# Small inputs ahead of the large matrices, and set-up work of VectorE behind the first layer norm, in a four-sequence transformer chain

## The edit

The loads of x, contexts, conditions, identity, columns and rows are issued in another order and from two queues: SyncE issues x of sequence 0, then the rows, the conditions and the rest; ScalarE issues the "early" matrices, identity and columns, and issues the other matrices only once the context of sequence 1 has landed. VectorE's set-up work becomes three steps of sequence 0 ("conds", "rows", "idents") in its string. The strings of all five engines and the tables of buffer homes are replaced by others, which interleave the same steps of the four sequences differently; only the first line of two of them is shown here. Nothing is computed in another way.

```diff
-    steps = norm(LN_L0) + [("l0_qkv",)] + [("products",)] * (s == 0)
+    steps = [("stats", LN_L0)] + [("conds",)] * (s == 0) + [("apply", LN_L0), ("turn", LN_L0)]
+    steps += [("rows",), ("idents",)] * (s == 0) + [("l0_qkv",)] + [("products",)] * (s == 0)
...
-DVE_STEPS = {"stats", "apply", "products", "l0_scores", "l0_normalise", "l0_router", "l0_router_norm", "l0_hidden", "l0_experts",
...
+DVE_STEPS = {"conds", "idents", "rows", "stats", "apply", "products", "l0_scores", "l0_normalise", "l0_router", "l0_router_norm", "l0_hidden", "l0_experts",
...
 ORDERS = {
     "pe":
-        "00121000201010001012100101012231020011312212110030300000203201032003000120011200031011212021310110313010222032"
...
+        "10101101011010211202011201201203212110302020320310113122323111101311120121100211110110000103100301213210010012"
...
     "dve":
-        "00121233000001111000022122101001011122120000332030003213311122211130130003222233232221000011000103233223233331"
...
+        "01010320230111100001011122020210110122202003303321111223111123300000000132111322222232330110110111012333232233"
...
             load_x(0)
+            sp.dma_start(rowf[0][:, :], ins["rows"]).then_inc(rows_loaded, 16)
             sp.dma_start(cond_all[:, :], ins["cond_all"]).then_inc(conds_loaded, 16)
-            sp.dma_start(ident[:, :], ins["ident"]).then_inc(ident_loaded, 16)
-            sp.dma_start(cols[:, :], ins["cols"]).then_inc(cols_loaded, 16)
-            sp.dma_start(rowf[0][:, :], ins["rows"]).then_inc(rows_loaded, 16)
             load_context(0)
...
             def max_turn(s, a, g):
                 key = (s, "maxT", a, g)
+                if a == A_L1:
+                    pe.wait_ge(ident_cast, 1)
...
-            pe.wait_ge(const_set, CONSTS + IDENTS)
+            pe.wait_ge(const_set, CONSTS)
...
-            load_matrices("early", "mod", "l0")
+            load_matrices("early")
+            act.dma_start(ident[:, :], ins["ident"]).then_inc(ident_loaded, 16)
+            act.dma_start(cols[:, :], ins["cols"]).then_inc(cols_loaded, 16)
             act.wait_ge(conds_loaded, 16)
             nc.scalar.activation(tanh_all[:, :], cond_all[:, :], ACT.Tanh, scale=0.5).then_inc(tanh_all_done, 1)
-            load_matrices("l1", "l2")
+            act.wait_ge(S["c_loaded"][1], 32)
+            load_matrices("mod", "l0", "l1", "l2")
...
+            def conditions(s):
+                dve.wait_ge(conds_loaded, 16)
+                dve.wait_ge(tanh_all_done, 1)
+                nc.vector.scalar_tensor_tensor(out=silu_all[:, :], in0=tanh_all[:, :], scalar=1.0, in1=cond_all[:, :],
+                                               op0=ALU.add, op1=ALU.mult).then_inc(silu_all_step, 1)
+                dve.wait_ge(silu_all_step, 1)
+                nc.vector.tensor_scalar(silu_all[:, :], silu_all[:, :], 0.5, None, ALU.mult).then_inc(silu_all_step, 1)
+                for i in range(B):
+                    nc.vector.tensor_copy(condB[i][:, :], cond_all[:, i:i + 1].to_broadcast([128, 128])).then_inc(silu_all_step, 1)
+
+            def identity_cast(s):
+                dve.wait_ge(ident_loaded, 16)
+                nc.vector.tensor_copy(identb[:, :], ident[:, :]).then_inc(ident_cast, 1)
+
+            def rows_split(s):
+                dve.wait_ge(rows_loaded, 16)
+                split_rows(0, 0)
+
             nc.vector.memset(onesb[:, :], 1.0).then_inc(const_set, 1)
             nc.vector.memset(twosb[:, :], 2.0).then_inc(const_set, 1)
             for e in range(NONE_):
                 nc.vector.memset(SINGLE[e][:, :], 0.0).then_inc(psum_zeroed, 1)
-            dve.wait_ge(conds_loaded, 16)
-            dve.wait_ge(tanh_all_done, 1)
-            nc.vector.scalar_tensor_tensor(out=silu_all[:, :], in0=tanh_all[:, :], scalar=1.0, in1=cond_all[:, :],
-                                           op0=ALU.add, op1=ALU.mult).then_inc(silu_all_step, 1)
-            dve.wait_ge(silu_all_step, 1)
-            nc.vector.tensor_scalar(silu_all[:, :], silu_all[:, :], 0.5, None, ALU.mult).then_inc(silu_all_step, 1)
-            dve.wait_ge(ident_loaded, 16)
-            nc.vector.tensor_copy(identb[:, :], ident[:, :]).then_inc(const_set, 1)
-            for s in range(B):
-                nc.vector.tensor_copy(condB[s][:, :], cond_all[:, s:s + 1].to_broadcast([128, 128])).then_inc(silu_all_step, 1)
-            dve.wait_ge(rows_loaded, 16)
-            split_rows(0, 0)
             follow(dve_order, dict(
+                conds=conditions, idents=identity_cast, rows=rows_split,
                 stats=norm_stats, apply=norm_apply, products=products_out, l0_scores=l0_max, l0_normalise=l0_normalise,
```

More of the change, by code:

```diff
@@ L163 @@
-        "33222133313232322212331333223322233222323322232",
+        "10101101011010211202011201201203212110302020320310113122323111101311120121100211110110000103100301213210010012"
+        "32000322220302002223021101132223111112220221102110233233211111133232011332100133313031330003330033221001003200"
+        "03120030222020320022210311203122232221122110120211101231121331311112333313212001013333033310003030333100030122"
+        "20300320030221222110022220302302230222122011202113323301333133101033331031332333133120320301023300112032320311"
@@ L164 @@
+        "01120022311131223112201110021231212331101301123313001323021031300000022000220002323322222211123300102002022303"
+        "33020333333000332333322223302323323233322323323",
     "act":
-        "00121002010100100121010112320200113212112330230032003000200000130222301131101003311112111313222312220222221212"
-        "00102000000032002032330133311333303300131113111121331322122122202222200020101002100030002033322303301133310330"
-        "30131123111111122132301322200222102102220320112102033033333333212123313111301230300120011223230032002000003202"
@@ L168 @@
-        "1332013331131100333112121111311313313223221331233222333332232232223322",
+        "10101111001120112020120120023122113020230303223130311121211211111101300103100100310002300022202332223122202211"
+        "01120211111213211213331333303333310010030001003020002220323222322212202011121011111111321221333333130333331000"
+        "03000300012110022202323022322222102011213110033331033333313312320103002032320110231131223122011002112311131123"
+        "3130320213000000200233322221120002000223303333003323322223323332332233",
@@ L169 @@
     "dve":
-        "00121233000001111000022122101001011122120000332030003213311122211130130003222233232221000011000103233223233331"
-        "11101111000223223323222000101000011332332323323000101111111000222232232233010111331331210322032303022121000301"
-        "3323101002031030300002002123211310101110320313132102201101113333223333123131231322231323312222133323222332232",
+        "01010320230111100001011122020210110122202003303321111223111123300000000132111322222232330110110111012333232233"
@@ L173 @@
+        "03300101001001222322223230311101010111232323233333100101010000122123123222233000101233330033033111221203022332"
+        "31111311032310121101011123121230200000130300032202201232122022102210103133330330302330233220333030223223332233"
+        "23",
     "pool":
-        "01230120000011111030012222211000023322333010111233322211000002323330100111132230222111000002322303330113120101"
-        "13300022112220003211002033110103330000223113221201110331213332210111333233321312332232332221332232",
+        "01321021111100300012211222000111123223313031000322223301101112230331301100022322321000112312131233301130033000"
@@ L176 @@
+        "11211010223221211313210123331011000131212300022020300320220121323322020201333330303232323330223323",
     "sp":
-        "00001111001222210000232333010111323221210000232333001113132222110002020333033111130000121222020211103133303132"
-        "2221313323013323232132",
+        "11110001012222001112123313310000322232001111223331301000322322002121113333113300001111002222121323331000031302"
+        "2202023233320133323023",
 }
@@ L181 @@
     "pair":
-        "00220222012122102120100122102101212101210012012021102020120120102120121210102102010212012102102121021201021001"
-        "01201102120201201201210201201021020021002121010010210021202000210120120201201201210211001202102102002012020122"
-        "1021001202001002011211201010210221120212121201200220121110000020020202210220012201220221001000101",
+        "00220220220210012010201102102112012021210122012201202112012021201201201010012012020120210120120101201201201212"
+        "01201210210212012101020211201102120210211021021021020121020120212012010210102102201211221021120212020102002112"
+        "2122120101211201001201101001212110210112102212210210220000110102110101211212200201122111221222101",
     "single":
-        "00101101010100101011101010101010100011011001010011010111100110101001011011011010011011001101010011001010101011"
-        "01010010110010010110101010000110101101001001000011010010110000101011110011011101011010010101001111001011011010"
-        "100001001010000010111100010001001111100001100001111110010001",
```

(16 more changed lines are left out.)

## What the kernel has to compute

```python
# block 0: router over three experts
nx = layer_norm(x) * gamma + beta
weights = softmax((nx @ Wq) @ (ctx @ Wk).T * H ** -0.5)
evidence = weights @ (ctx @ Wv)
combined = concat([nx, evidence, anchor])
h = silu(combined @ e_w1 + e_b1)                       # three experts
routed = sum((h @ e_w2 + e_b2) * softmax(combined @ router_W + router_b))
x = x + sigmoid(silu(combined @ gate_w1) @ gate_w2) * (routed @ out_w + out_b)
# block 1: x = x + attention(ada_ln(x, cond), ada_ln(ctx, cond)), 16 heads of 8
# block 2: x += gate * self_attention; x += cross_attention; x += gate * gelu_mlp
# block 3: x += gate * windowed attention; x += gate * attention over the 16
#          largest scores of each row (top_k); x += gate * swiglu_mlp
```

## Where the time went without the edit

| what | value |
|---|---|
| three timed runs | 642.30, 633.71, 642.32 us; median 642.3 us |
| profiled execution, its time and span | 641.39 us, 639.5 us |
| TensorE matmul, busy | 489.0 us (76%) |
| VectorE, busy | 450.4 us (70%) |
| ScalarE, busy | 265.6 us (42%) |
| GpSimd, busy | 171.9 us (27%) |
| mean granted TensorE clock | 0.84 of full speed |
| chain that ended last | PE 44%, DVE 38%, ACT 7%, DMA 4%, issue 4% |
| read from HBM, written | 24.68 MB, 16.26 MB |

### Profiler output for the unedited kernel

The page is one execution under the profiler, slowest core; times in us unless marked ns, Lnnn a source line. Parts: engine busy times, 40 slices in busy tenths (PEclk is TensorE's granted clock), DMA queues, the critical chain, the costliest instruction groups (busy, mean ns, idle before and its releaser), DMA issues.

```text
span 639.5 us, 12646 instructions
## 1 busy us (share of the span) xinstructions
PE 489.0 (76%) x4745; PEld 299.4 (47%) x4745; DVE 450.4 (70%) x1395; ACT 265.6 (42%) x450; POOL 171.9 (27%) x277
## 2 busy tenths in 40 slices
PE   0688989899988888878888778786867815746787
PEld 0547766556534344444456435453443503323455
DVE  1444436767877757675529369978999899999933
ACT  0123232264676667655774744342522103313321
POOL 0100033113532223332222532252424112222120
PEclk9958888699999899998989959667867657568689
DMA  8250014303443444241340551044121300000000
GB/s 338 59 166 1 1 35 106 58 3 100 106 102 95 101 101 100 75 108 42 79 101 3 149 131 24 2 108 91 53 51 34 75 1 2 2 0 2 1 9 17
DMA packets 42105, 42.12 MB, mean 66 GB/s; under 512 B 3747, under 2 KB 38970, under 8 KB 39614
## 3 DMA queue, kind: packets, MB, share of 16 engines
q1 hardware_dynamic: 41326, 36.66, 24.2%
q10 hardware_dynamic: 720, 4.66, 1.8%
HBM read 24.68 MB, written 16.26 MB: 64 GB/s over the span
## 4 chain that ended last, share of the span: by engine, by line
PE 44%; DVE 38%; ACT 7%; DMA 4%; issue 4%; POOL 1%; SPq 1%; POOLq 0%; ACTq 0%; DVEq 0%
PE single L785 7%; DVE rowmax L1212 7%; DVE s L1247 6%; DVE m L1240 5%; DVE s L1265 5%; PE single L569 5%; DVE m L1260 5%; PE pair L669 4%; ACT PT L991 4%; PE pair L868 3%; PE pair L681 3%; PE pair L851 2%; PE pair L724 2%; PE pair L738 2%; DMA row_vectors<-in_rows 2%
## 5 line engine op out<-in xcount | busy, mean ns | idle before, releaser
L991 ACT ACTIVATE PT<-pair 128x1024 f32<-128x1024 f32 x136 | 137.1, 1024 | 85.9 <-PE pair L840 66.4
L1212 DVE TENSOR_REDUCE rowmax<-pair 128x4 f32<-128x1024 f32 x96 | 113.1, 1219 | 34.5 <-PE pair L724 34.1
L785 PE MATMUL single<-PT,V 128*9 128x256 f32 x1024 | 75.3, 414 | 7.4 <-ACT PT L991 6.1
L1372 POOL TENSOR_SCALAR mask<-s 128x1024 bf16<-128x1024 f32 x32 | 33.5, 1048 | 115.1 <-DVE s L1265 96.5
L1316 POOL TENSOR_TENSOR rstd<-ve,minus_half 128x2 f32<-128x2 f32 x36 | 25.6, 712 | 104.5 <-DVE ve L1073 103.7
L1240 DVE MAX8 m<-pair 128x8 f32<-128x256 f32 x128 | 45.3, 416 | 10.8 <-PE pair L820 10.5
L559 PE MATMUL single<-ident,natural 128*128 128x128 f32 x112 | 25.7, 314 | 35.4 <-DVE natural L1083 30.8
L1247 DVE MATCH_REPLACE8 s<-m,pair 128x256 f32<-128x256 f32 x128 | 51.5, 414 | 0.0
L1265 DVE MATCH_REPLACE8 s<-m,s 128x256 f32<-128x256 f32 x128 | 50.9, 408 | 0.0
L1260 DVE MAX8 m<-s 128x8 f32<-128x256 f32 x128 | 44.7, 410 | 0.0
L903 ACT CAST negmax<-single 16x256 bf16<-16x256 f32 (+1 forms) x48 | 17.1, 356 | 60.5 <-PE single L770 60.5
(11 more groups left out here) (161 smaller groups left out, 932.7 us busy)
## 6 DMA issues: line engine op xcount, KB each, us to landing
arena<-parts_scratch SPq DMA_DIRECT2D x40, 384.0 KB, 5.3
parts_scratch<-arena SPq DMA_DIRECT2D x40, 192.0 KB, 2.3
parts_scratch<-arena SPq DMA_DIRECT2D x40, 128.0 KB, 1.9
parts_scratch<-arena SPq DMA_DIRECT2D x40, 64.0 KB, 1.7
weights<-in_mats ACTq DMA_DIRECT2D x1, 1664.0 KB, 7.5
weights<-in_mats ACTq DMA_DIRECT2D x1, 1412.5 KB, 10.5
weights<-in_mats SPq DMA_DIRECT2D x1, 1280.0 KB, 6.3
gates<-gates_scratch SPq DMA_DIRECT2D x4, 320.0 KB, 7.3
```

The costliest lines, as they stand in the source:

```text
L785: mm = pe.matmul(single(out_key)[VQ * c:VQ * c + VC, 0:T], V[s][:, k * H + h, :], PT[e][:, c % 2, k, :], start=(k == 0), stop=(k == NT - 1 ...
L991: nc.scalar.activation(PT[e][:, :, :, :].rearrange("p a b t -> p a (b t)"), pair(key)[:, :, :], ACT.Exp, scale=SCALE).then_inc(pair_done(k ...
L1212: nc.vector.tensor_reduce(maxima_of(s, a, j // n)[:, :, :, j % n].rearrange("q t p -> q p t"), pair(key)[:, :, :].rearrange("q p (t k) -> ...
```

## Measured

Run time went up by 2.3%.

The first comparison gave 648.22 us as the median of three runs (647.76 to 652.50) beside 642.3 us before: a ratio of 1.0227 (95% interval 1.0156 to 1.0298). The ratios leave out executions over 1.5% above the fastest of the same kernel and the medians keep them, so a ratio can differ from the quotient of the two medians beside it: for the three comparisons these quotients are 1.009, 1.000 and 1.002. The first ratio is close to what the fastest of the three executions before gives (648.22 / 633.71 = 1.023). So the changed kernel was level to 2.3% slower, and in no comparison faster. Single executions of the kernel before spread from 629 to 650 us, so a single execution shows little about the total time.

What follows compares the result with a forecast made beforehand. It took the head to be bound by data arrival and VectorE's fixed order; 7 us from the products plus 3 us from scores and values made 642 - 10 = 632 us, leaned 1 us faster to 631 us, range 621 to 642.

Steps and rivals of the forecast that it cites:

- The first transpose near 8 us: Head: with statistics no longer behind the split of the bias rows, TensorE's first transpose moves from 19.65 to near 8 us.
- The shared products near 19 us, 7 us gained: Head: the shared products, at 26.17 us before, should start near 19 us, since rows must still be split and spread.
- 10 us in all: Head: 7 us from the shared products plus 3 us from sequence 1's scores and values filling part of the wait.
- 3 us from scores and values that fill the wait: Head: sequence 1's scores and values now stand ahead of the shared products; a score product was 1.97 us, with values 3 us.
- No slack stage swallows the gain: Later stages: they have little slack by busy time, so the gain reaches the end: 642 - 10 = 632 us.
- The new orders could add or take some 8 us: All engines: new orders and buffer homes could shift the time some 8 us, the spread of three times before (633.7 to 642.3).
- leaned 1 us to the fast side: Total time: within the some 8 us for new orders and homes, 1 us was taken off 632, giving 631 us.
- The path named for the slow side: Top-16 stage: other sequences' work comes ahead of what VectorE needs, ending at 645 us; slower by over 2% had 0.04.
- The other path named there: Head: the spread of the rows queues behind the matrices as the rows did (13 us), also ending at 645 us.

Runs made afterwards that it cites:

- the changed kernel's second profile: The changed kernel timed again with no edit, beside the kernel before: 638.67 us (median of 10) beside 638.81 us, ratio 1.0023.

## Looking back

### Why the prediction was wrong

The forecast was 631 us: a gain of 10 us in the head, the loads and set-up work at the start of the kernel, which reaches the end, with new order strings that do no harm. Measured were 648.2 us beside 642.3 us in the first comparison. Over three comparisons the ratios to the kernel before were 1.023 (1.016 to 1.030), 1.002 (0.999 to 1.006) and 1.006 (1.002 to 1.011).

**The main cause.** The change swaps the order strings and buffer homes of all engines along with the head, and the new strings lose about as much as the head wins. On one chip, with the kernel before at 638.8 us, the new head with the old strings took 634.4 us (ratio 0.993, 0.988 to 0.998), the old head with the new strings 641.9 us (1.011, 1.006 to 1.016), and both together 638.7 us (1.002, 0.999 to 1.006). That explains why the gain is missing. It doesn't explain the 2% by which the first comparison was slower, which stays open below.

The strings lose their time in the middle of the run. From the first update of x that ends block 0 (66 to 79 us) to the first window maxima of block 3 (310 to 317 us) the two kernels with the old strings took 237.3 and 237.5 us. Those with the new strings took 246.9, 246.1 and 247.1 us in three traces of the changed kernel and 247.7 us with the old head. In the new strings sequence 1 leads in place of sequence 0, and ahead of its first top-16 product TensorE has 310 steps of the other sequences in place of 302. From the last update of x that ends block 0 to its first MAX8, the instruction that opens the top-16 work, VectorE is busy for about the same time with either set (131.1 us in the changed kernel, 131.7 us before). But TensorE runs 2118 matmuls in that stretch in place of 2067, and from 159 to 316 us VectorE waits 9.8 us for TensorE ahead of the gated updates of x in place of 5.0 us (13.0 us with the old head and the new strings). That the additional steps of other sequences cause these waits is the likely reading; it was not tested by itself. From 440 us on VectorE is busy over 37 of every 40 us up to 600 us, when the top-16 work is nearly done, which leaves little room to make up for a late opening of that work.

**"The first transpose near 8 us".** Nearly right: 9.15 us, from 19.65 us. VectorE's first layer-norm statistics no longer wait for the bias rows, and started at 3.96 us.

**"The shared products near 19 us, 7 us gained".** The shared products are the small matmuls of all modulations, which wait until the bias rows are split and spread. The forecast was wrong for this kernel: they started at 23.09 us, gained 3.1 us, and took 12.3 us in place of 9.4 us, so VectorE took them up at 35.54 us against 35.64 us. Two things were left out. VectorE's new string puts the split of the rows behind the statistics of all four sequences and the normalising of two, with a wait of 1.48 us for x of sequence 1 among them, so the spread was issued from 12.43 us. With the new head and the old strings it was issued from 7.75 us and the products started at 19.00 us, the forecast time. And TensorE, which now starts early and then waits 6.9 us, ran the whole first group at half clock, 6.11 us for 28 matmuls against 3.29 us. The Trainium skill ("TensorE: Matmul & The Clock Gate", HAM oscillation) says that a wait for data between bursts lets the clock fall, so that the next burst begins at the half rate; the trace agrees, with a granted clock of 0.50 from 20 to 24 us.

**"10 us in all".** This sum was 7 us from the products and 3 us from scores and values that fill the wait. The head by itself was worth less: with the old strings the new head led by 6.7 us at the first update of x, and the timed medians lie 4.4 us apart. The changed kernel led by 8.9 us at this mark in the first trace, close to the forecast, but next to nothing of that came from the products (0.1 us), and part of it is the new strings, which put another sequence in front. With the old head they led by 13.2 us at this mark. That 8.9 is near 10 is luck.

**"No slack stage swallows the gain".** This is the step that failed. In the first trace of the changed kernel the lead of 8.9 us at the first update of x had become a lag of 0.5 us at the first window maxima and of 3.4 us at the first MAX8. Busy shares (TensorE 28.41 of 32 us from 64 us on, VectorE 77.20 of 80 us from 480 us on) tell that an engine works, not that it works on what the end waits for. With the old strings behind the same head the lead was kept: 6.7 us at the first update, 7.1 us at the first MAX8.

**"The new orders could add or take some 8 us".** The size was fair (the new strings cost 3.1 us with the old head and 4.2 us with the new in timed medians, some 10 us in the traced stretch), but it was taken from the spread of repeated runs of one kernel, which says nothing of other strings, and the forecast then leaned 1 us to the fast side without a row that spoke for it. The term was put at nothing, or a gain, where the runs show a cost. The path named for the slow side, other sequences' work ahead of what VectorE needs, fits what the traces show, though ahead of the top-16 stage and not in it. The other path named there, that the spread of the rows queues behind the matrices, came in part: it landed 6.37 us after its last issue, against the 13 us of the rows.

**What stays open.** Which engine's string, or which buffer home, loses the time was not isolated: with the new strings up to 160 us and the old ones behind, or the other way round, the kernel was 5% and 7% slower, so the splice itself cost more than what was sought. Nor is it shown why the first comparison gave 1.023 and the later two 1.002 and 1.006. Beside the changed kernel's second profile, the first has a lower granted clock (0.805 against 0.815 over the span) and falls behind step by step: 1.0 us at the first update of x, 1.8 us at the first window maxima, 3.9 us at the first MAX8, 6.0 us at the end. Over all 25 timed executions of the changed kernel the time goes with the clock: the four slowest, 647.8 to 652.5 us, are the four with the lowest clock, 0.792 to 0.809, and three of the four are those of the first comparison. So TensorE's clock was lower in all three of its executions, and that the clock caused the longer time is likely, not shown; nor is it known what lowered it. Part of the 1.023 may also hang on the kernel before: of its three executions one took 633.7 us and two 642.3 us, and against the median the first comparison is 1.009.

### What to carry to other kernels

When a change comes with new order tables, time four kernels: old and new head, each with old and new tables. A lead won early is only worth what is left of it at the stage that sets the end; follow it by marks, here the first update, the first window maxima and the first MAX8, and the mark at which it vanishes tells where to look. Look up which sequence a mark belongs to: here the leader changed with the strings. A spread of repeated runs is no estimate for what another order does.

### What the runs showed of the hardware that was not expected

- TensorE's granted clock fell while it was busy: in the kernel before it was busy 3.96 of 4 us from 24 us on and 4.00 of 4 us from 28 us on, and the clock went from 1.00 (2.4 GHz) by way of 0.62 to 0.50 (1.2 GHz), in the stretch of the shared products, matmuls of 4 columns. So the first group of products (28 matmuls) took 3.29 us and the second (14) 3.13 us, about twice as long for each. It need not be so: with the old head and the new strings, where TensorE had been busy 3.40 of 4 us from 20 us on (2.79 of 4 in the kernel before), the clock stayed at 1.00 from 24 us and 0.93 from 28 us, and the same two groups took 3.19 and 1.70 us. In the changed kernel, which waited ahead of them, both groups ran at half clock, 6.11 and 3.13 us. Stretch, length, busy time of TensorE, clock, DMA share and GB/s in the kernel before:

```profile
24.00:28.00 4.00, 3.96 (x25) 1.00 0.00 0
28.00:32.00 4.00, 4.00 (x25) 0.62 0.00 0
32.00:36.00 4.00, 4.00 (x10) 0.50 0.00 0
```

  The same with the old head and the new strings:

```profile
24.00:28.00 4.00, 4.00 (x28) 1.00 0.00 0
28.00:32.00 4.00, 4.00 (x32) 0.93 0.00 0
```

- The six small writes that spread the rows, of some 3 KB each, landed 5.4 to 7.5 us after the last was issued in the kernels with the new head, while the large matrices were under way (6.37 us in the changed kernel). The Trainium skill ("DMA: Bandwidth & Descriptors", the table of fixed and variable time) gives some 2 us for a DMA that only pays its fixed cost, in the GpSimd path; the trace's time, with DMA at 403 GB/s from 16 to 20 us, is some three times that.
- The same pair of kernels gave ratios of 1.023, 1.002 and 1.006 in three sessions, with the interval of the first apart from the other two: an interval from three runs did not cover what another session gave. The changed kernel's granted clock was 0.795 to 0.809 in the first session, 0.813 to 0.825 in the second, and 0.792 to 0.823 in the third.
